# Attention units taken in pairs, with transposes four units behind the scores

**Profile.** The page is one execution under the profiler, slowest core; times in us unless marked ns, Lnnn a source line. Parts: engine busy times, 40 slices in busy tenths (PEclk is TensorE's granted clock), DMA queues, the critical chain, the costliest instruction groups (busy, mean ns, idle before and its releaser), DMA issues.

```text
span 667.8 us, 9808 instructions
## 1 busy us (share of the span) xinstructions
PE 636.4 (95%) x3115; PEld 513.1 (77%) x3115; DVE 420.9 (63%) x925; ACT 336.5 (50%) x696; POOL 298.9 (45%) x264
## 2 busy tenths in 40 slices
PE   4799989999999979999999999999999999999997
PEld 3676768788887857888788788788788788788774
DVE  4755434567876568458458548638647737747855
ACT  1454423332332378458548638638737746745831
POOL 5332101121113458448448629628727826833800
PEclk9899989999999979999999999999999999999999
DMA  7401102132110110101011012021012011000301
GB/s 268 141 1 65 62 1 64 53 106 94 63 63 1 63 63 1 33 33 63 0 63 63 0 63 63 0 63 63 0 63 63 0 63 63 0 0 20 76 1 64
DMA packets 24469, 33.84 MB, mean 51 GB/s; under 512 B 8201, under 2 KB 8249, under 8 KB 24449
## 3 DMA queue, kind: packets, MB, share of 16 engines
q1 hardware_dynamic: 23872, 33.59, 15.5%
q10 hardware_dynamic: 576, 0.00, 0.0%
HBM read 32.53 MB, written 1.05 MB: 50 GB/s over the span
## 4 chain that ended last, share of the span: by engine, by line
PE 64%; issue 14%; DVE 6%; ACT 6%; POOL 5%; DMA 2%; SPq 1%; POOLq 0%; DVEq 0%; ACTq 0%
PE bank L298 18%; PE bank L300 18%; PE bank L299 17%; PE bank L755 6%; POOL prob L445 3%; DMA wk_raw<-in_L_xattn_Wkv_dram 2%; ACT prob L1131 2%; POOL wq_lo L436 2%; ACT probT_hi L1140 1%; ACT wo_hi L1110 1%; PE bank L571 1%; DVE probT_lo L1519 1%; DVE o_lo L1530 1%; DVE neg_max L1507 1%; POOL x L479 1%
## 5 line engine op out<-in xcount | busy, mean ns | idle before, releaser
L445 POOL TENSOR_TENSOR prob<-prob,exp_inv 128x512 f32<-128x512 f32 x128 | 133.1, 1041 | 95.1 <-DVE exp_inv L1514 94.5
L1131 ACT ACTIVATE prob<-bank,neg_bias 128x512 f32<-128x512 f32 x128 | 88.8, 694 | 70.1 <-DVE neg_bias L1509 69.4
L1519 DVE TENSOR_TENSOR probT_lo<-bank,probT_hi 128x512 fp32r<-128x512 f32 x128 | 87.8, 686 | 19.0 <-ACT probT_hi L1140 16.7
L1507 DVE TENSOR_REDUCE neg_max<-bank 128x1 f32<-128x512 f32 x128 | 87.7, 685 | 2.5
L1140 ACT CAST probT_hi<-bank 128x512 fp32r<-128x512 f32 x128 | 75.1, 587 | 19.0 <-PE bank L755 17.5
L755 PEld LDWEIGHTS bank<-ident,prob 128*128 128x128 f32 x512 | 64.1, 143 | 24.3 <-POOL prob L445 8.5
L755 PE MATMUL bank<-ident,prob 128*128 128x128 f32 x512 | 78.4, 276 | 4.5 <-POOL prob L445 3.7
L298 PE MATMUL bank<-probT_hi,v_hi 128*128 128x512 f32 x128 | 57.7, 451 | 3.3 <-DVE probT_lo L1519 3.3
L1501 DVE SCALAR_TENSOR_TENSOR q_lo<-bank,bias_q,q_hi 128x512 fp32r<-128x512 f32 x32 | 24.1, 752 | 55.7 <-ACT q_hi L1116 55.7
L425 POOL TENSOR_TENSOR w_lo<-w_raw,w_hi 128x1024 fp32r<-128x1024 f32 x7 | 16.7, 2387 | 87.4 <-ACT w_hi L1076 87.4
L1116 ACT ACTIVATE q_hi<-bank,bias_q 128x512 fp32r<-128x512 f32 x32 | 22.0, 688 | 62.4 <-PE bank L300 50.7
(11 more groups left out here) (194 smaller groups left out, 1420.0 us busy)
## 6 DMA issues: line engine op xcount, KB each, us to landing
wq_raw<-in_L_xattn_Wq_dram SPq DMA_DIRECT2D x32, 256.0 KB, 3.2
wo_raw<-in_L_xattn_Wo_dram SPq DMA_DIRECT2D x32, 256.0 KB, 3.1
w_raw<-in_L_ffn_w_dram SPq DMA_DIRECT2D x7, 512.0 KB, 3.5
w_raw<-in_L_ffn_w2t_dram SPq DMA_DIRECT2D x7, 512.0 KB, 3.4
wk_raw<-in_L_xattn_Wkv_dram SPq DMA_DIRECT2D x2, 1024.0 KB, 9.4
wv_raw<-in_L_xattn_Wkv_dram SPq DMA_DIRECT2D x4, 256.0 KB, 6.4
x<-in_x_dram SPq DMA_DIRECT2D x2, 512.0 KB, 8.6
ctx_raw<-in_ctx_dram SPq DMA_DIRECT2D x1, 1024.0 KB, 11.3
```

Of the source, the lines that this page charges most:

```text
L445: nc.gpsimd.tensor_tensor(prob[:, u % 4, :], prob[:, u % 4, :], exp_inv[:, u:u + 1].to_broadcast([P, CTX]), ALU.mult).then_inc(prob_made, 1)
L1131: nc.scalar.activation(prob[:, u % 4, :], s_bank(u), ACT.Exp, bias=neg_bias[:, u:u + 1], scale=SCALE, accum_out=exp_sum[:, u:u + 1]).then_ ...
L1507: nc.vector.tensor_reduce(neg_max[:, u:u + 1], s_bank(u), AX_X, ALU.max, negate=True).then_inc(nb_made, 1)
L1519: nc.vector.tensor_tensor(probT[quad % 2][1][:, :, j * P:(j + 1) * P], bank[2 + u % 2][:, :].rearrange("p (m n) -> p m n", m=MT), probT[qu ...
```

**Old kernel.**

- time of the profiled execution: 669.72 us
- its span: 667.8 us
- PE busy: 636.4 us (95%)
- DVE / ACT / POOL busy: 420.9 / 336.5 / 298.9 us
- granted TensorE clock, 260 to 640 us: 1.00
- PE busy in each 50 us from 260 to 610 us: 49.43 to 49.57 us
- row maximum (DVE L1507): 128 x 685 ns
- exponential (ACT L1131): 128 x 694 ns
- normalisation (POOL L445): 128 x 1041 ns
- high part (ACT L1140): 128 x 587 ns

**Task.**

```python
x = x + matmul(fake_quant(layernorm(x)), fake_quant(ctx))     # x: 2x256x512, ctx: 2x512x512
x = x + ffn0(layernorm(x))                    # block argmax picks 56 of 1792 rows per token
# cross attention, 32 query heads, 8 key/value heads, head size 128
h = layernorm(x)
q = (h @ Wq + bq).reshape(B, L, NKV, G, HDIM)
k_, v_ = split(ctx @ Wkv + bkv, 2, axis=-1)   # each reshaped to B, Lk, NKV, HDIM
attn = softmax(einsum('blkgd,bmkd->bkglm', q, k) / sqrt(128))
o = einsum('bkglm,bmkd->blkgd', attn, v)
x = x + o.reshape(B, L, 4096) @ Wo + bo
x = x + ffn1(layernorm(x))                    # top-1 of 8 low-rank experts
```

**Modification.** Scores, transposes and value steps are issued by pairs of units: eight transposes (units 2p - 4 and 2p - 3), scores of 2p and 2p + 1, two value steps. In the head of a group the pairs 2 and 3 have one output step behind each. VectorE, ScalarE follow the same order, two more exponentials and inverses are made at the end of the group before, and the weight splits are hung on pairs. Transposes 12 and 13 stand ahead of the value steps (2, 0) and (2, 1), and 14 and 15 behind the first query product of the next group.

```diff
--- before.py
+++ after.py
@@ -30,13 +30,14 @@
 ROUND = 1.5 * 2.0 ** 23
 SCALE = 1.0 / HDIM ** 0.5
 UNITS = 16
+PAIRS = UNITS // 2
 KB = 1024
 
 
 
-HIGH_WQ, LOW_WQ = (0, 2, 4, 6), (1, 3, 5, 7)
-HIGH_WO, LOW_WO = (9, 11, 13, 15), (10, 12, 14, 15)
-HIGH_WO_LAST, LOW_WO_LAST = (8, 9, 10, 12), (9, 10, 12, 13)
+HIGH_WQ, LOW_WQ = (1, 1, 2, 3), (1, 3, 5, 7)
+HIGH_WO, LOW_WO = (4, 5, 6, 7), (9, 11, 13, 15)
+HIGH_WO_LAST, LOW_WO_LAST = (4, 5, 6, 6), (9, 11, 13, 13)
 
 
 SETUP = (("ctx", 0), ("ctx", 1), ("ctx", 2), ("ctx", 3), ("ctx", 4), ("ctx", 5), ("ctx", 6), ("ctx", 7), ("bias",), ("c1",),
@@ -785,6 +786,8 @@
                     output_part(g, t, j, last)
 
             def output_part(g, t, j, last):
+                if last and t == 0:
+                    pe.wait_ge(w_lo, 8 * NKV - G + j + 1)
                 ins = mm3(out_bank(t, last), lambda s: o[s][:, j, t * P:(t + 1) * P], lambda s: wo[s][:, j, :],
                           j == 0, j == G - 1)
                 if j == G - 1:
@@ -804,15 +807,23 @@
                     ins = nc.tensor.transpose(bank[4][:, j * P:(j + 1) * P], b_raw[:, j, :], ident[:, :])
                 ins.then_inc(bT_made, 1)
 
+            def pair(g, p):
+
+                for u in (2 * p - 4, 2 * p - 3):
+                    transpose_p(g, u)
+                for u in (2 * p, 2 * p + 1):
+                    scores(g, u)
+
             def group_head(g):
 
+                for u in range(2):
+                    scores(g, 2 + u)
+                    output_part(g - 1, 3, u, False)
 
                 pe.wait_ge(vs_lo, 2 * g)
-                for u in range(2, 7):
-                    scores(g, u)
-                    if u >= 3:
-                        transpose_p(g, u - 3)
-                        output_part(g - 1, 3, u - 3, False)
+                for p in (2, 3):
+                    pair(g, p)
+                    output_part(g - 1, 3, p, False)
 
             def first_group_head():
                 project_q(0, 0)
@@ -825,34 +836,32 @@
                 scores(0, 2)
                 project_q(0, 3)
                 scores(0, 3)
-                transpose_p(0, 0)
-                for u in range(4, 7):
-                    scores(0, u)
-                    transpose_p(0, u - 3)
+                pair(0, 2)
+                pair(0, 3)
 
             def group_rest(g, last):
-                for u in range(7, UNITS):
-                    scores(g, u)
-                    transpose_p(g, u - 3)
-                    values(g, (u - 7) // 4, (u - 7) % 4)
-                if not last:
-                    next_q(g, 0)
+                for p in range(4, PAIRS):
+                    pair(g, p)
+                    for m in range(2):
+                        values(g, (p - 4) // 2, 2 * (p % 2) + m)
+                transpose_p(g, 12)
                 transpose_p(g, 13)
+                values(g, 2, 0)
                 values(g, 2, 1)
                 if last:
-                    pe.wait_ge(w_lo, 8 * NKV)
                     output(g, 0, True)
                 else:
+                    next_q(g, 0)
+                transpose_p(g, 14)
+                transpose_p(g, 15)
+                if not last:
                     next_q(g, 1)
-                transpose_p(g, 14)
                 values(g, 2, 2)
                 values(g, 2, 3)
-                if not last:
-                    next_q(g, 2)
-                transpose_p(g, 15)
                 if last:
                     output(g, 1, True)
                 else:
+                    next_q(g, 2)
                     next_q(g, 3)
                 for m in range(MT):
                     values(g, 3, m)
@@ -1150,36 +1159,36 @@
                                      bias=bias_v[:, 0:1]).then_inc(o_hi, 1)
 
             def group(g, last):
-                for u in range(UNITS):
-                    if u == 12:
-                        o_high(g, 0)
-                    if u >= 3:
-                        p_high(g, u - 3)
-                    if u >= 1:
-                        exponentials(g, u)
+
+                for p in range(1, PAIRS + 1):
+                    if p >= 2:
+                        p_high(g, 2 * p - 4)
+                        exponentials(g, 2 * p - 1)
+                        p_high(g, 2 * p - 3)
+                        if p == 6:
+                            o_high(g, 0)
+                        if p < PAIRS:
+                            exponentials(g, 2 * p)
                     for i in range(KD):
-                        if not last and u == HIGH_WQ[i]:
+                        if not last and p == HIGH_WQ[i]:
                             if i == 0:
 
                                 act.wait_ge(q_made, 4 * g + 4)
                             query_weight_high(g + 1, i)
-                        if u == (HIGH_WO_LAST if last else HIGH_WO)[i]:
+                        if p == (HIGH_WO_LAST if last else HIGH_WO)[i]:
                             out_weight_high(g, i)
                 o_high(g, 1)
                 if not last:
                     q_high(g + 1, 0)
-                p_high(g, 13)
+                p_high(g, 14)
+                p_high(g, 15)
                 if not last:
                     keys_high(g, 0)
                     q_high(g + 1, 1)
-                p_high(g, 14)
-                if not last:
                     keys_high(g, 1)
                 o_high(g, 2)
                 if not last:
                     q_high(g + 1, 2)
-                p_high(g, 15)
-                if not last:
                     q_high(g + 1, 3)
                     values_high(g, 0)
                 else:
@@ -1189,7 +1198,8 @@
                 o_high(g, 3)
                 if not last:
                     values_high(g, 1)
-                    exponentials(g + 1, 0)
+                    for u in range(3):
+                        exponentials(g + 1, u)
 
             query_weight_high(0, 0)
             query_weight_high(0, 1)
@@ -1203,8 +1213,10 @@
             x_high(1)
             q_high(0, 0)
             q_high(0, 1)
+            exponentials(0, 0)
             q_high(0, 2)
-            exponentials(0, 0)
+            exponentials(0, 1)
+            exponentials(0, 2)
             q_high(0, 3)
             with act.Fori(0, NKV - 1) as g:
                 group(g, False)
@@ -1542,48 +1554,55 @@
                 tile_moments(t)
 
 
+            def pair(g, p):
+                p_low(g, 2 * p - 4)
+                inverse(g, 2 * p - 1)
+                row_max(g, 2 * p)
+                p_low(g, 2 * p - 3)
+                row_max(g, 2 * p + 1)
+                inverse(g, 2 * p)
+
             def group_head(g, first):
                 nc.vector.tensor_copy(bias_v[:, :], bias_all[:, bass.ds(NHEAD + NKV + g, 1)]).then_inc(bv_set, 1)
-                for u in range(2, 7):
-                    row_max(g, u)
-                    inverse(g, u - 1)
-                    if u >= 3:
-                        p_low(g, u - 3)
+                for p in (2, 3):
+                    pair(g, p)
                 if not first:
                     add_output(g - 1, 3, False)
 
             def group_rest(g, last):
-                for u in range(7, UNITS):
-                    row_max(g, u)
-                    inverse(g, u - 1)
-                    p_low(g, u - 3)
-                    if u == 12:
+                for p in range(4, PAIRS):
+                    pair(g, p)
+                    if p == 6:
                         o_low(g, 0)
+                p_low(g, 12)
                 inverse(g, 15)
+                p_low(g, 13)
                 o_low(g, 1)
                 if not last:
                     query_biases(g + 1)
                     q_low(g + 1, 0)
-                p_low(g, 13)
-                if not last:
-                    q_low(g + 1, 1)
                 else:
                     add_output(g, 0, True)
                     moments_after_output(0)
                 p_low(g, 14)
+                p_low(g, 15)
+                if not last:
+                    q_low(g + 1, 1)
                 o_low(g, 2)
                 if not last:
                     q_low(g + 1, 2)
-                p_low(g, 15)
-                if not last:
                     q_low(g + 1, 3)
                     o_low(g, 3)
                     add_output(g, 0, False)
                     row_max(g + 1, 0)
+                    add_output(g, 1, False)
                     inverse(g + 1, 0)
-                    add_output(g, 1, False)
                     row_max(g + 1, 1)
                     add_output(g, 2, False)
+                    inverse(g + 1, 1)
+                    row_max(g + 1, 2)
+                    inverse(g + 1, 2)
+                    row_max(g + 1, 3)
                 else:
                     add_output(g, 1, True)
                     moments_after_output(1)
@@ -1607,7 +1626,11 @@
             q_low(0, 2)
             inverse(0, 0)
             row_max(0, 1)
+            inverse(0, 1)
+            row_max(0, 2)
+            inverse(0, 2)
```

(1 more changed line is left out.)

**Effect.** About level: a run takes 0.33% less time than it did.

The changed kernel takes 667.29 us (median of 20 runs, 664.67 to 669.54) against 669.76 us (667.17 to 671.84) of the kernel before: ratio 0.9967, 95% interval 0.9952 to 0.9982. That is 2.5 us less.

What follows compares the result with a forecast made beforehand. TensorE was taken to set the attention stage's time, its product stream almost gapless. Removed waits of minus 7.4 us and new head waits of plus 3 us gave net minus 4.4 us: 665.4 us, range 661.5 to 671.

Steps and rivals of the forecast that it cites:

- Eight transposes in a row cost 0.88 us: Attention stage, TensorE: eight transposes in a row should cost 0.88 us, the same as twice four, so no gain.
- The wait at (2, 0) goes: Value product behind transpose 12, waiting for unit 11's low part: a loss of 0.68 us, in 8 groups 5.4 us, goes.
- that at transpose 2 goes: Seven group heads, transpose 2 waiting for its normalised row: 7 x 0.28 = 2.0 us goes.
- The head's short pair makes new waits: Group head: VectorE needs 3.2 us against 2.95 us, transposes 3 and 5 wait 0.15 to 0.3 us each, plus 3 us.
- The other side: Full pairs: VectorE's fixed order delays each second transpose 0.15 us, 8.4 us on top, ending at 674 us; slower 0.15.
- my net of -4.4 us: Whole kernel: minus 7.4 us of removed waits and plus 3 us of new waits in the heads.

**Why the prediction was right in its time, and where its terms were off.**

I had forecast 665.4 us (661.5 to 671), 4.4 us less than before; measured were 667.29 us against 669.76 us, 2.5 us less, 2.7 us from the first scores on.

**The main cause.** The change removes two waits of TensorE per group and makes two new ones of nearly the same length, so its waits alone bring almost nothing: 6.8 us go and 6.5 us come over the kernel. Removed: 0.68 us at value step (2, 0), which had stood right behind transpose 12 while VectorE wrote the low part of unit 11, and 0.34 us at transpose 2. New: 0.50 us each at transposes 3 and 5. That the first wait was real and the largest piece is shown by moving this value step alone in the kernel before: 664.28 us against 668.43 us, ratio 0.9925 (0.9902 to 0.9948), and 51.66 us per group against 52.36 us before and 52.13 us with the whole change.

What is left as a gain comes from two terms that I had not forecast: the first group is 1.3 us shorter, and the products stand a little closer, 1.5 us over eight groups; the last group's output gives 0.5 us back. That the time came out faster and inside the range is therefore in good part luck.

**"Eight transposes in a row cost 0.88 us, no less than twice four."** Right: 0.87 us. What I did not foresee is that the products became a little closer in the paired order: from a score product to what comes next are 0.229 us in place of 0.231 us, from a value product 0.230 us in place of 0.232 us (means of 200 and more distances between 285 and 590 us, without waits). With the transposes that is some 0.2 us per group. The other kernels with single units have 0.230 to 0.231 us for scores, the others with pairs 0.229 us, so it goes with the order. For the scores the trace shows where: the last product ahead of transposes has 0.236 us, and before that was a score product in every unit; between two score products nothing changed (0.229 us both times). For the value products no run tells why.

**"The wait at (2, 0) goes, 0.68 us in 8 groups; that at transpose 2 goes, 0.28 us in 7."** Right in kind, and for the value step in size. At transpose 2 the loss is 0.34 us, since its four transposes also took 0.41 us in place of 0.35 us. But the last group had another pattern: its transpose 2 never waited, and its step (2, 0) neither, so the counts are 7 and 6: 7 x 0.68 + 6 x 0.34 = 6.8 us, not 7.4 us.

**"The head's short pair makes new waits of 0.45 us per group, from VectorE."** This is the term that was mis-sized: 1.0 us in each of six heads and 0.6 us in the last, 6.5 us in place of 7 x 0.45 = 3.2 us. I had counted VectorE's work for a pair (3.2 us against 2.95 us of TensorE's) and no other engine's. The chain that led to transpose 5 of the changed kernel, followed back from it, shows what else is in it (start us, us, what):

```profile
395.41 0.78 ACT wq_hi L1115 x2
...
396.34 0.59 ACT probT_hi L1149
...
396.96 0.69 DVE probT_lo L1531
...
397.74 0.70 DVE neg_max L1519
...
398.70 0.40 issue
...
399.43 0.51 ACT wq_hi L1115
399.94 0.49 ACT probT_hi L1149
...
400.46 0.69 DVE probT_lo L1531
...
401.24 0.70 DVE neg_max L1519
...
402.04 0.69 DVE probT_lo L1531
...
402.77 0.66 PE bank L756 x4
```

ScalarE casts weights of the next queries ahead of the first high part of the head and again ahead of that of unit 2; the high part starts late, VectorE's low part and maximum follow, and the second low part of the pair comes last. With these casts cut to 8 columns (and GpSimd's splits moved later, which alone changed nothing, 52.14 us per group) the new waits fell from 1.0 to 0.5 us and the group to 51.61 us. The last group of the changed kernel has no such casts, and its two new waits cost 0.31 + 0.27 us: without the casts the forecast of 0.45 us is nearly met. That the other half comes from VectorE's order in the pair is argued from the chain, no run shows it alone.

The Trainium skill, "TensorE: Matmul & The Clock Gate", section "Architectural detail: the array is 16× 32×32, not 1× 128×128", says that ScalarE and VectorE take their instructions strictly in order. The trace agrees: the second low part of the pair, which ends the chain, starts at 402.04 us, right behind the maximum, whose scaling is under way since 401.96 us, while its high part was ready at 401.59 us (401.00 + 0.59).

**"The other side: the order low part, maximum, low part, maximum comes late in full pairs too, 674 us."** It did not: a full pair takes 3.65 us without a wait. Nor is the order the fault. With both low parts of a pair ahead of the maximum in the head alone, a group took 54.05 us and the kernel 681.49 us, since later maxima delay exponentials, high parts and low parts in turn.

**Terms that I left out.** In the first group ScalarE waits for the next query weights from memory (2.10 us before, 1.48 us after), and TensorE idles 3.66 us before and 2.91 us after. Up to the first value step, with the same work counted, the changed kernel needs 18.8 us from the first scores, the one before 20.1 us; the four kernels with this order and full casts needed 18.8 to 19.3 us, the three with the old one 20.1 to 20.4 us. No run separates this term further. In the last group the output parts of quad 1 stand behind unit 13, and the first output product starts 1.84 us behind the last value product in place of 1.08 us; a wait of 0.31 us ahead of transpose 13 that the kernel before has there is gone, so the net is 0.5 us. With the output parts ahead of unit 13 again the first output product started 0.52 us earlier. The last stretch, from the first output step of group 6 to that of group 7, is 0.86 us longer, which holds this and the two new waits of the last head.

The account from the first scores on: -1.34 us to the first value step, -0.85 us from there to the first output step, -1.33 us over six groups, +0.86 us in the last stretch, -0.02 us behind it, together -2.7 us. Against my net of -4.4 us: the removed waits +0.6 us (6.8 in place of 7.4 us), the new waits +3.3 us (6.5 in place of 3.2 us), the closer products and transposes -1.5 us (eight times 0.17 to 0.19 us), the first group -1.3 us, the last group's output +0.5 us: -2.8 us, 0.1 us from what was measured. Unforeseen gains made up for most of the mis-sized waits.

**What to carry to other kernels.**

When a wait on the busiest engine comes from one instruction that stands too close behind its operand, move that instruction: here one value step brought 0.75% (0.70 us per group), the regrouping of everything 0.33% (0.23 us per group). When a loop is regrouped, check its shortest body, here the head with one filler step in place of two, and add up for it the whole chain over all engines, side work such as weight casts included, not each engine's busy time. Don't reorder an engine by the wait that is seen last: its other outputs feed the same chain one step on. Here, with both low parts of a pair ahead of the maximum, the group took 54.05 us in place of 52.13 us.

**What the runs showed of the hardware that was not expected.**

The stall of the first group costs twice. TensorE's granted clock by stretch, before and after (us, PE, PEld, DVE, ACT and POOL busy, PEclk, DMA share, GB/s):

```profile
242.00:244.00 2.00, 0.87 (x5) 0.87 (x5) 1.31 (x4) 2.00 (x6) 1.96 (x2) 0.50 0.05 17
244.00:246.00 2.00, 2.00 (x8) 1.33 (x7) 1.97 (x6) 1.72 (x6) 2.00 (x3) 0.50 0.00 0
246.00:248.00 2.00, 2.00 (x9) 1.60 (x8) 1.34 (x5) 1.52 (x4) 2.00 (x3) 0.50 0.01 4
248.00:250.00 2.00, 1.74 (x11) 1.32 (x10) 1.56 (x5) 1.46 (x4) 1.72 (x3) 0.94 0.00 0
```

```profile
242.00:244.00 2.00, 1.52 (x7) 1.36 (x8) 1.57 (x5) 2.00 (x5) 2.00 (x3) 0.69 0.01 4
244.00:246.00 2.00, 2.00 (x7) 1.50 (x6) 1.77 (x5) 1.17 (x4) 1.98 (x3) 0.50 0.00 0
246.00:248.00 2.00, 2.00 (x14) 1.77 (x13) 1.58 (x5) 2.00 (x7) 1.75 (x2) 0.95 0.03 8
```

TensorE had idled 3.66 us before and 2.91 us after; then its clock stands at 0.50, the lower of its two levels (1.2 GHz), and a product takes 0.43 us in place of 0.23 us. Before, TensorE worked at that level from 243.1 to about 248.2 us, after from about 242.8 to 246.2 us, 5.1 us against 3.4 us. At 0.43 us in place of 0.23 us about half of that is lost, 2.5 against 1.7 us: an estimated 0.8 us of the 1.3 us that the changed kernel gains up to its first value step. The Trainium skill, "TensorE: Matmul & The Clock Gate", section on the HAM clock gate, has the same two levels, a full and a half rate; the trace agrees.

The same fall can come and go in code that was not changed. Between 28 and 34 us, long ahead of attention, the granted clock was 0.72 in the profile of the kernel before, behind 3.44 us without a TensorE record, and 1.00 in that of the changed kernel, behind 2.58 us. The 0.28 of 6 us that are missing, an estimated 1.7 us, are most of the 2.2 us by which the first scores of the changed kernel start earlier. What makes the stall longer in one execution than in another stays open. A comparison of two single profiles should look at the clock in the stretches that the change doesn't touch.
